# Moving the last down projection behind the expert products, and a shorter softplus opening

### Which function is being tuned?

```python
x = x + tanh(g_xattn[0]) * attention_mix(layernorm(x), ctx)
n = layernorm(x)
hdn = silu((n @ gate_w.T) * gate_s) * ((n @ up_w.T) * up_s)
x = x + tanh(g_ffn[0]) * (hdn @ down_w.T) * down_s      # "x2", the down projection
# a state-space scan over ctx, 16 states, gated by the normalised x
delta = softplus(dt_w @ dt_lo + dt_b)
state = state * exp(delta * A) + delta * u * B_t          # one scan per state
x = x + tanh(g_xattn[1]) * (sum over states(state * C_t) + D * u) * silu(z(layernorm(x)))
# 2048 experts by product keys: top 8 of two halves, then top 8 of the sums
q = layernorm(x) @ Wq;  scores, indices = topk(q . keys)
hidden = silu(layernorm(x) . e_down[indices]) * relu(scores)
out = x + tanh(g_ffn[1]) * (hidden @ e_up[indices])
```

### What was edited?

The last sequence's down projection (`down_x2`) moves behind the e_down products of the first expert stage and writes to bank 7 instead of 6; its addition on VectorE (`x2`) moves into the second key selection, before the weighing; what hangs on it (normalisation, gate projection `turn_z`) moves with it and takes bank 4. ScalarE's copies of the last y and its gate activations move between or behind the expert activations. The queries of the first expert stage are computed earlier in the last sequence. In the opening the softplus correction loses its Tanh and the step that uses it. GpSimd waits for VectorE's two first products, and its third power (of the six remaining tiles) comes one scan state earlier.

```diff
--- before.py
+++ after.py
@@ -35,10 +35,10 @@
 X1_AT = (11, 9, 9)
 X2_AT = (15, 13, 13, 14)
 TURNED = (None, 15, 15)
-X3_AT = 4
+X3_AT = 3
 NORM_X1 = (4, 6, 9)
-NORM_X2 = (5, 7, 10, 11)
-NORM_X3 = (8, 12, 13)
+NORM_X2 = (5, 7, 10, 12)
+NORM_X3 = (8, 11, 13)
 FAR = 1e27
 FLAT = -1e-24
 PAD = S + DC - 1
@@ -159,7 +159,6 @@
         T_ps = ps[:, 4, :].rearrange("p (k s) -> p k s", k=2)
         mm_ps = ps[:, 5, :].rearrange("p (k s) -> p k s", k=2)
         z_ps = ps[:, 7, :].rearrange("p (k s) -> p k s", k=2)
-        down_ps_v = ps[:, 6, :].rearrange("p (k s) -> p k s", k=2)
         out_ps = [ps[:, 7, 0:D], ps[:, 4, 0:D]]
         W_ps = ps[:, 0:4, :].rearrange("p b (j g r) -> p (b j) g r", g=GROUPS, r=ROWS)
 
...
@@ -235,6 +234,12 @@
         def turn_xl_ps(i):
             return T_ps if i == 0 else mm_ps
 
+        def turn_z_ps(i):
+            return z_ps if i < B - 1 else T_ps
+
+        def down_bank(b):
+            return 6 if b < B - 1 else 7
+
         def span(h):
             return slice(h * HT, h * HT + HT)
 
@@ -409,10 +414,11 @@
 
             power(0, TB, 2)
             pool.wait_ge(du_ready, 2 * NC)
+            pool.wait_ge(first_ready, NC)
             for g in range(1, STATES):
                 times_b(g)
             for g in range(2 * DS):
-                if g == 1:
+                if g == 0:
                     power(TB, NT - TB, 3)
                 if g == (HB * UNITS + X3_AT) // NC + 1:
                     power(0, TB, NORM_X3[0])
@@ -428,8 +434,8 @@
 
             all_added(pool, B)
             pool.memset(arena[:, 8 * T:14 * T], 0.0).then_inc(xw_cleared, 1)
+            power(TB, TB, NORM_X3[1])
             power((B - 1) * TB, TB, NORM_X2[B - 1])
-            power(TB, TB, NORM_X3[1])
             power(HB * TB, HB * TB, NORM_X3[2])
 
 
@@ -508,10 +514,6 @@
             def sp_exp(h, c):
                 act.wait_ge(spa_ready, part_of(h, c))
                 act.activation(sp_e[h][:, c, :], du[:, c, span(h)], ACT.Exp, scale=-1.0).then_inc(spe_ready, 1)
-
-            def sp_tanh(h, c):
-                act.wait_ge(spe_ready, part_of(h, c))
-                act.activation(du[:, c, span(h)], du[:, c, span(h)], ACT.Tanh, scale=0.5).then_inc(spi_ready, 1)
 
             def sp_relu(h, c):
                 act.activation(delta[:, c, span(h)], dt_out(h, c), ACT.Relu, bias=dt_b[:, c:c + 1]).then_inc(spv_ready, 1)
@@ -539,8 +541,6 @@
                 sp_exp(0, c)
             copy_xd(1)
             act.activation(A[:, :], A[:, :], ACT.Exp).then_inc(act_step, 1)
-            for c in range(NC):
-                sp_tanh(0, c)
             act.wait_ge(act_step, 1)
             act.mul(A[:, :], A[:, :], -1.0).then_inc(act_step, 1)
             copy_xlT(0)
@@ -554,8 +554,6 @@
                 sp_exp(1, c)
             copy_attT(0)
             for c in range(NC):
-                sp_tanh(1, c)
-            for c in range(NC):
                 sp_ln(0, c)
             for c in range(NC):
                 sp_relu(1, c)
@@ -571,7 +569,7 @@
 
             def silu_zT(i):
                 act.wait_ge(zT_ps, i + 1)
-                act.activation(zT[:, i], z_ps, ACT.Silu).then_inc(sz_ready, 1)
+                act.activation(zT[:, i], turn_z_ps(i), ACT.Silu).then_inc(sz_ready, 1)
 
             def decay(g):
                 half, state, c = g // (DS * NC), g // NC % DS, g % NC
@@ -645,11 +643,11 @@
                     if not more:
                         if now == 1:
                             normed(xl, 0, NORM_X3[0], xn_ready)
+                        if now == 2:
+                            copy_xnT_0()
                         if now == 5:
-                            copy_xnT_0()
-                        if now == 7:
                             copy_queries_0(0)
-                        if now == 9:
+                        if now == 8:
                             copy_queries_0(1)
                         if now == 11:
                             copy_sims_0(0, 0)
@@ -675,12 +673,6 @@
                         if now == X1_AT[b] + 5:
                             copy_x2T(b + 1)
             all_added(act, B)
-            save_y(2)
-            save_y(3)
-            act.wait_ge(zT_ready, 1)
-            act.activation(zT[:, 1], zT[:, 1], ACT.Silu).then_inc(sz_ready, 1)
-            silu_zT(2)
-            gate_x(3)
 
             def keys_in(i):
                 act.wait_ge(xnT_ps, i + 1)
@@ -700,26 +692,34 @@
                 act.activation(GT[:, 2 * n:2 * n + 2, :], ps[:, 5 + n % 2, :].rearrange("p (r t) -> p r t", r=2),
                                ACT.Silu).then_inc(g_ready, 1)
 
-            def next_in(b):
-                keys_in(b + 1)
-                copy_sims(b + 1, 0)
-
-                act.wait_ge(xc_ready, b * TB + TB)
-                copy_sims(b + 1, 1)
-
             def experts(b, more):
                 for n in range(ROWS // 2):
                     hidden_silu(b, n)
                     if more and n == 3:
                         normed(xl, (b + 1) * TB, NORM_X3[2], xn_ready)
                 if more:
-                    next_in(b)
+                    keys_in(b + 1)
+                    copy_sims(b + 1, 0)
+
+                    act.wait_ge(xc_ready, b * TB + TB)
+                    copy_sims(b + 1, 1)
 
             for n in range(ROWS // 2):
                 hidden_silu(0, n)
-            silu_zT(3)
+                if n == 1:
+                    save_y(2)
+                    save_y(3)
+                if n == 3:
+                    act.wait_ge(zT_ready, 1)
+                    act.activation(zT[:, 1], zT[:, 1], ACT.Silu).then_inc(sz_ready, 1)
+                    silu_zT(2)
             normed(xl, TB, NORM_X3[1], xn_ready)
-            next_in(0)
+            keys_in(1)
+            copy_sims(1, 0)
+            gate_x(B - 1)
+            silu_zT(B - 1)
+            act.wait_ge(xc_ready, TB)
+            copy_sims(1, 1)
             with act.Fori(1, B - 1) as b:
                 experts(b, True)
             experts(B - 1, False)
@@ -816,16 +816,10 @@
                 dve.scalar_tensor_tensor(sp_e[h][:, c, :], sp_w[h][:, c, :], 1.0, sp_e[h][:, c, :], ALU.subtract, ALU.subtract)\
                     .then_inc(spc_ready, 1)
 
-            def sp_share(h, c):
-                dve.wait_ge(spi_ready, part_of(h, c))
-                dve.wait_ge(spc_ready, part_of(h, c))
-                dve.scalar_tensor_tensor(sp_e[h][:, c, :], du[:, c, span(h)], 1.0, sp_e[h][:, c, :], ALU.add, ALU.mult)\
-                    .then_inc(spp_ready, 1)
-
             def sp_sum(h, c):
                 dve.wait_ge(spv_ready, part_of(h, c))
-                dve.wait_ge(spp_ready, part_of(h, c))
-                dve.scalar_tensor_tensor(delta[:, c, span(h)], sp_e[h][:, c, :], -0.5, delta[:, c, span(h)], ALU.mult, ALU.add)\
+                dve.wait_ge(spc_ready, part_of(h, c))
+                dve.tensor_tensor(delta[:, c, span(h)], delta[:, c, span(h)], sp_e[h][:, c, :], ALU.subtract)\
                     .then_inc(sps_ready, 1)
 
             def softplus(h, c):
@@ -849,8 +843,6 @@
                 sp_one(0, c)
             for c in range(NC):
                 sp_rounded(0, c)
-            for c in range(NC):
-                sp_share(0, c)
             dve.wait_ge(act_step, 2)
             dve.tensor_scalar(A[:, :], A[:, :], FLAT, None, ALU.min).then_inc(a_ready, 1)
             normalise(0)
@@ -861,8 +853,6 @@
                 sp_one(1, c)
             for c in range(NC):
                 sp_rounded(1, c)
-            for c in range(NC):
-                sp_share(1, c)
             for c in range(NC):
                 softplus(0, c)
             attn.begin(0)
@@ -917,7 +907,7 @@
             def x2(b):
                 feed.begin(b)
                 dve.wait_ge(down_ps, b + 1)
-                dve.tensor_tensor(tile(b * TB, TB), tile(b * TB, TB), ps[:, 6, :], ALU.add).then_inc(x2_ready, 1)
+                dve.tensor_tensor(tile(b * TB, TB), tile(b * TB, TB), ps[:, down_bank(b), :], ALU.add).then_inc(x2_ready, 1)
                 dve.wait_ge(x2_ready, b + 1)
                 sums(feed, feed_step, b * TB, TB)
                 feed.end()
@@ -958,8 +948,6 @@
                 if not kept(g // NC):
                     times_c(g)
 
-            x2(B - 1)
-
             def times_y(i):
                 dve.wait_ge(sz_ready, i + 1)
                 dve.wait_ge(y_saved, i)
@@ -1029,6 +1017,7 @@
                 dve.tensor_scalar(V[:, 2, :], best[:, :, :].rearrange("p h k -> p (h k)"), 0.0, None, ALU.max)\
                     .then_inc(top_step, tops.one())
                 if between is not None:
+                    x2(B - 1)
                     weigh(*between)
                 dve.wait_ge(top_step, pairs_done)
 
@@ -1227,7 +1216,7 @@
 
             def turn_z(i):
                 pe.wait_ge(zl_ready, i * TB + TB)
-                turn(z_ps, zl, zT_ps)
+                turn(turn_z_ps(i), zl, zT_ps)
 
             def add_unit(src, c, signal):
                 for t in range(HB * TB):
```

(22 more changed lines are left out.)

### What does the profiler show before the change?

The page is one execution under the profiler, slowest core; times in us unless marked ns, Lnnn a source line. Parts: engine busy times, 40 slices in busy tenths (PEclk is TensorE's granted clock), DMA queues, the critical chain, the costliest instruction groups (busy, mean ns, idle before and its releaser), DMA issues.

```text
span 374.6 us, 6282 instructions
## 1 busy us (share of the span) xinstructions
PE 315.4 (84%) x2216; PEld 258.4 (69%) x2216; DVE 300.9 (80%) x767; ACT 148.8 (40%) x272; POOL 142.1 (38%) x118
## 2 busy tenths in 40 slices
PE   5757378979998699979994989898559999999797
PEld 2216256759677587767873877787458889888695
DVE  2988998998999977999969963799939994899620
ACT  1899437446839634646532331124102042113100
POOL 6200698899889787897433100010000000000000
PEclk9985589999999889989996999999969999999999
DMA  8760052463774338342000202002020201002100
GB/s 221 236 175 2 2 187 84 142 201 117 252 218 147 113 114 280 115 132 65 2 0 1 44 0 44 2 1 72 1 44 3 55 15 42 0 10 61 44 2 28
DMA packets 21099, 30.63 MB, mean 82 GB/s; under 512 B 3097, under 2 KB 11377, under 8 KB 20817
## 3 DMA queue, kind: packets, MB, share of 16 engines
q1 hardware_dynamic: 17376, 25.11, 22.7%
q10 hardware_dynamic: 3456, 5.04, 4.0%
q0 software_dynamic: 240, 0.16, 0.3%
HBM read 25.97 MB, written 1.18 MB: 72 GB/s over the span
## 4 chain that ended last, share of the span: by engine, by line
PE 38%; DVE 11%; issue 3%; POOL 2%; DMA 1%; SPq 1%; ACT 1%; DVEq 0%; POOLq 0%; ACTq 0%
PE ps L1428 11%; PE ps L1408 11%; PE ps L1420 6%; PE ps L1258 2%; PE ps L1267 2%; PE ps L1234 2%; POOL sb_arena L430 1%; DVE sb_arena L988 1%; DVE sb_arena L1086 1%; PE ps L1305 1%; DMA sb_arena<-sb_arena 1%; PE ps L1377 1%; PE ps L1294 1%; SPq L338 1%; PE ps L1391 1%
## 5 line engine op out<-in xcount | busy, mean ns | idle before, releaser
L400 POOL TENSOR_TENSOR sb_arena<-sb_du,sb_arena 128x1024 f32<-128x1024 f32 x31 | 73.7, 2390 | 1.7 <-DVE sb_du L836 1.5
L1428 PE MATMUL ps<-sb_e_up,sb_arena 128*128 128x256 f32 x256 | 57.1, 382 | 1.4 <-DVE sb_arena L988 1.4
L1428 PEld LDWEIGHTS ps<-sb_e_up,sb_arena 128*128 128x128 f32 x256 | 48.1, 190 | 8.4 <-DVE sb_arena L988 1.6
L587 ACT ACTIVATE ps<-sb_delta,sb_A 128x512 f32<-128x512 f32 x64 | 43.6, 688 | 19.5 <-DVE sb_arena L905 13.8
L407 POOL TENSOR_TENSOR sb_arena<-sb_arena 128x1024 f32<-128x1024 f32 x16 | 37.7, 2356 | 18.4 <-DVE sb_arena L893 18.0
L893 DVE TENSOR_TENSOR_SCAN ps<-ps,sb_arena 128x512 f32<-128x512 f32 x32 | 39.0, 1219 | 4.5 <-ACT ps L587 4.5
L1408 PE MATMUL ps<-sb_arena,sb_e_down 128*128 128x256 f32 x192 | 41.9, 379 | 0.0
L988 DVE TENSOR_TENSOR sb_arena<-sb_arena,ps 128x2048 f32<-128x2048 f32 x8 | 18.3, 2287 | 28.5 <-PE ps L1420 28.5
L700 ACT ACTIVATE sb_arena<-ps 128x512 f32<-128x512 f32 x32 | 19.0, 596 | 55.8 <-PE ps L1408 55.8
L1408 PEld LDWEIGHTS ps<-sb_arena,sb_e_down 128*128 128x128 f32 x192 | 36.5, 190 | 5.0
L893 DVE TENSOR_TENSOR_SCAN sb_arena<-ps,sb_arena 128x512 f32<-128x512 f32 x32 | 38.0, 1209 | 1.4 <-ACT ps L587 1.4
(11 more groups left out here) (159 smaller groups left out, 528.3 us busy)
## 6 DMA issues: line engine op xcount, KB each, us to landing
sb_arena<-bc_scratch SPq DMA_DIRECT2D x64, 256.0 KB, 3.5
sb_arena<-sb_arena SPq DMA_DIRECT2D x32, 96.0 KB, 2.2
sb_e_down<-e_downT ACTq DMA_DIRECT2D x1, 2048.0 KB, 8.5
sb_e_up<-e_up ACTq DMA_DIRECT2D x1, 2048.0 KB, 9.6
sb_x<-x SPq DMA_DIRECT2D x1, 1024.0 KB, 8.0
out<-sb_delta SPq DMA_DIRECT2D x8, 128.0 KB, 1.7
sb_gate_w<-gate_wT SPq DMA_DIRECT2D x1, 704.0 KB, 8.2
sb_up_w<-up_wT SPq DMA_DIRECT2D x1, 704.0 KB, 9.4
```

The source lines that it names most:

```text
L400: pool.tensor_tensor(dBu[:, slot], du[:, :, half * HT:half * HT + HT], bbc[:, slot, :].unsqueeze(1).to_broadcast([P, NC, HT]), ALU.mult).t ...
L587: act.activation(h_ps[:, g % BANKS, :], delta[:, c, half * HT:half * HT + HT], ACT.Exp, scale=A[:, c * DS + state:c * DS + state + 1]).the ...
L1428: last = pe.matmul(out_ps[s], GT[:, r, s * P:s * P + P], e_up[:, r, :], start=(r == 0), stop=(r == ROWS - 1))
```

### How fast was the old version?

| | |
|---|---|
| median of 3 runs | 376.5 us (375.13 to 376.61) |
| the profiled execution | 376.67 us, span 374.6 us, mean granted TensorE clock 0.941 |
| TensorE matmul busy | 315.4 us (84%) |
| VectorE busy | 300.9 us (80%) |
| ScalarE busy | 148.8 us (40%) |
| GpSimd busy | 142.1 us (38%) |

### What was expected?

The prediction took VectorE as nearly always busy in the scans and its key selection as ending last at the seam; 2.2 + 2.1 + 0.7 + 4.8 = 9.8 us, 9 taken off, gave 367.5 us, range 363.5 to 372.0.

### What happened to the run time?

New time over old: 0.966, so faster.

The changed kernel takes 364.75 us (median of 4 runs, 361.68 to 367.50) against 376.56 us (375.13 to 377.89) for the kernel before: ratio 0.966, 95% interval 0.9577 to 0.9743. The longest of the four runs, which is also the profiled one, was in a slower state of the chip, so the ratio is of the other three (361.68, 363.55 and 365.96 us), about 12.8 us less than before. The forecast was 367.5 us in a range of 363.5 to 372.0 us.

A forecast was written before the change was run, and what follows sets the result against it.

The forecast's parts named there:

- The opening: Softplus up to the scans: Tanh dropped 2.2 us, second first product 2.1 us, earlier power 0.7 us, carried through the scans.
- the shorter softplus: In the opening: a Tanh pair of 1.15 us per half and the VectorE step behind it go, about 2.2 us.
- the earlier power: In the opening: moving GpSimd's power forward removes a stall of ScalarE, about 0.7 us.
- The seam: Between scans and experts: adding and key selection about 4 us earlier, first weighing about 4.8 us earlier.
- The moved addition and its statistics: On VectorE in front of the weighing: addition 0.69 us and its statistics, together an estimated 2 us.
- The rival at the seam: Between scans and experts: ending TensorE's 5.54 us wait brings nearly the whole gain, 371 to 372 us; no chance given.
- the way to a slower kernel: Last scans: reordered queries stall ScalarE's decays, opening's gain lost, near 379 us; slower by over 0.5% had chance 0.04.
- The sum: Whole kernel: terms add to 9.8 us, of which 9 us were taken off because overlaps usually return some.

### Why was the prediction right?

The main cause is at the seam between scans and experts: VectorE's selection of keys no longer waits for a down projection that stood on TensorE ahead of the last additions. With the shorter opening already in place, moving the projection (and what hangs on it) took the kernel from 373.21 to 367.91 us, 5.3 us. The second cause is the shorter opening, which alone made the kernel faster by 1.2% (ratio 0.9878, 0.9808 to 0.9949, about 4.6 us). A third, which the forecast left out, is one digit that was worth 0.7% by itself. The rest of the change without the opening, these last two and the earlier queries together, gave 2.2% (ratio 0.9776, about 8.4 us); the two ratios multiply to 0.9657, where the whole change measured 0.966.

- **The opening, forecast at 5.0 us.** The change drops the Tanh and the step behind it, holds GpSimd back until VectorE has made its two first products (the inputs of the first scans), and takes one of GpSimd's powers earlier. Together this gave 5.7 us up to the second sequence's attention, 0.7 us more than forecast. The first products were ready 4.15 us earlier: 2.15 us because the second of them went from 2.84 us to 0.69 us, as forecast, and 2.0 us by the shorter softplus, where 2.2 us had been put down. (The forecast had read 0.69 us from a product with one input in PSUM; the first of the two products themselves, with both inputs in SBUF, took 0.68 us before.) The trace gives the earlier power a wait of 1.45 us that went from a scan, where 0.7 us had been put down. At the end of the scans 3.4 us of the lead were left in that trace; the measured time fell by 4.6 us. Part of the lead was lost near 80 to 86 us, where TensorE ran at the lower clock and a scan waited 3.85 us instead of 1.18 us. That this belongs to the earlier opening and not to chance is not shown: all four traces with the new opening have a wait of 2.0 us or more there, but so does one of the four with the old one.
- **The seam, forecast at 4.8 us.** From the last product of the scans to the first weighing, VectorE's product of the expert activations with their weights, it took 30.03 us before and 25.09 us after: 4.9 us, beside the 5.3 us in the times. The reason was the one given: the selection of keys on VectorE sets that end, and its start hung on the 6.03 us down projection. It now starts 1.1 us behind the last product, where it was 5.1 us. The moved addition and its statistics, estimated at 2 us, took 1.9 us ahead of the weighing (206.97 to 208.86 us).
- **The rival at the seam falls.** Its claim was that the gain came from ending TensorE's 5.54 us pause ahead of the e_down products. Rearranging ScalarE's list alone, with the down projection left in place, ended that pause and brought only 0.4% (ratio 0.9963, 0.9928 to 0.9998). A long pause of the busiest engine was worth 1.9 us in the trace, because VectorE's selection, on which the weighing hangs, started as late as before.
- **What the forecast left out.** The change also puts the first sequence's last addition one scan unit earlier, one digit in the diff. That alone made the kernel faster by 0.7% (ratio 0.9926, 0.9903 to 0.9948): with the old place TensorE had waited 3.42 us for it, its granted clock was 0.67 from 126 to 132 us (0.72 to 0.84 in three other traces), and VectorE waited 2.52 and 1.33 us behind it; with the new place TensorE waited 1.11 us, the clock stayed at 1.00 and both waits were gone. The earlier queries, of which the forecast spoke only as a risk, seem to cost something: in the last scans TensorE's granted clock fell to 0.50, and the last sequence's scans took about 37.4 us instead of 34.9 us. With the old order of the queries put back the kernel took 362.39 us, a ratio of 0.9611 (0.9575 to 0.9648) that overlaps the changed kernel's, so the times do not settle it. The forecast named a stall of ScalarE's decays in the last scans as the way to a slower kernel; that stall came, with 2.45 us, and was far too small to turn the sign.
- **The sum, and some luck.** 9 us were taken off, about 12.8 us went. The term that was missing is the last addition's place (2.8 us by the run that changed only it); with it, the opening's 4.6 us, the seam's 4.9 us and the 1.5 to 2.6 us that the early queries cost in the traces, 9.7 to 10.8 us are accounted for, and the measured interval (ratio 0.9577 to 0.9743 of 376.56 us) spans 9.7 to 15.9 us. What is left, about 2 to 3 us, lies within that interval and has no cause shown. That the total came so near owes something to luck: the two effects that the forecast gave no size, 2.8 us won and 1.5 to 2.6 us lost, go opposite ways.

The Trainium skill, page "SBUF — State Buffer", section "Who interferes with whom", says that a VectorE instruction with two inputs in SBUF contends with a GpSimd instruction that reads SBUF, and that the contention is an exclusive lock. The trace agrees: 2.84 us beside GpSimd's product and 0.69 us without it, for the same shape, and GpSimd's three products took 7.93 us and 6.97 us.

The Trainium skill, page "TensorE: Matmul & The Clock Gate", Part 1, says that the clock has two levels and that activity decides which is granted. By that rule a wait can cost more than its own length. The trace agrees: the 16 products behind the 3.42 us wait took 3.79 us, and 2.05 us behind a wait of 1.11 us.

### What carries over to other kernels?

At a seam between two stages, find the chain that ends last behind it, not the engine with the longest pause, and take out of that chain's way what only a later step needs: the same 6 us of work put VectorE's selection back by about 4 us ahead of the last additions, and behind the next products VectorE did not wait for it. Before moving work earlier to clear a queue, look at what it leaves in the queue where it was: in both traces with the queries moved up, the last sequence's scans took 1.5 to 2.6 us longer, and TensorE ran through part of them at half the clock (0.50). A single number in a schedule that decides when another engine may go on can be worth more than half of a rewritten stage (0.7% here, beside 1.2% for the whole opening).

### What did the runs show of the hardware?

One wait of TensorE's, of 0.85 us in a stretch where it was busy 3.92 of 5 us, was followed by about 10 us at half clock (0.50), in which eight small score products took 2.07 us and not 1.16 us. With the queries in their old order a wait of 0.90 us, in a stretch where it was busy 3.76 of 5 us, was followed by no such fall; what made the difference stays open.

Holding GpSimd back until VectorE had made its two products of 0.69 us cost GpSimd little: its three products took 6.97 us together and not 7.93 us, and ended 8.4 us behind the last of their inputs (50.75 - 42.31 us) where they had ended 8.0 us behind it (51.06 - 43.05 us). VectorE won 2.15 us by it.
